# A Mamba and mixture-of-experts layer: W_in's x half multiplied into the convolution's weights in stage 1

## The edit

W_in's x half is no longer applied to the tokens. Stage 1 multiplies it into the convolution's weights: for each tap and each chunk of 128 input channels the product of the transposed x half of W_in with the tap's matrix, 16 results of 128 by 512, two in each of the 8 groups, behind the group's transposes. ScalarE evicts each as the high part, VectorE as the low part. W_in's r half is split into high and low parts in stage 1 too. The convolution's raw weights (4 MB), the transposed x half and the r half (1 MB each) are loaded at the start of stage 1; before, W_in (2 MB) was loaded there and the raw weights at the start of the front. The logits are transposed group by group in stage 1 and no longer all at its end.

In the front xn itself is split into high and low parts, for the next batch while the current one is at W_x. A batch has 28 jobs in a ring of 7 banks: 8 of the convolution, with xn as its input, 8 of the r half in 3 fp32r passes, 4 of W_x, 8 of W_dt. The router's counting matmuls come after the fourth convolution job of the first batch.

```diff
 # stage 1, SyncE
-            eng.dma_start(t.W_in[:, :, :], d["W_in"].rearrange("(c p) n -> p c n", p=P)).then_inc(t.w_in, 16)
+            eng.dma_start(w_xT[:, :, :], d["W_in_xT"].rearrange("(c p) n -> p c n", p=P)).then_inc(cw_in, 16)
+            for k in range(KC):
+                eng.dma_start(conv_raw[:, k, :, :], d["conv_w"][k, :, :].rearrange("(c p) n -> p c n", p=P)).then_inc(cw_in, 16)
+            eng.dma_start(w_r[:, :, :], d["W_in"][:, DIN:2 * DIN].rearrange("(c p) n -> p c n", p=P)).then_inc(wr_in, 16)
 # stage 1, VectorE
+            def low_of_fused(g, i):
+                for j in range(2):
+                    eng.wait_ge(fused_hi, g * 4 + i * 2 + j + 1)
+                    eng.tensor_tensor(t.conv_lo[:, ds(g, 1), i * 2 + j, :].rearrange("p o n -> p (o n)"), pw[j][:, :],
+                                      t.conv_hi[:, ds(g, 1), i * 2 + j, :].rearrange("p o n -> p (o n)").bitcast(F32),
+                                      ALU.subtract).then_inc(fused_lo, 1)
...
+            group(0, 0, None)
+            eng.wait_ge(wr_hi, 1)
+            eng.tensor_tensor(t.wr_lo[:, :, :], w_r[:, :, :], t.wr_hi[:, :, :].bitcast(F32), ALU.subtract).then_inc(wr_lo, 1)
 # stage 1, ScalarE, in group(g, i), behind the copies of the transposes and the store of xnT
+                for j in range(2):
+                    eng.wait_ge(fused, g * 4 + i * 2 + j + 1)
+                    eng.activation(t.conv_hi[:, ds(g, 1), i * 2 + j, :].rearrange("p o n -> p (o n)"), pw[j][:, :],
+                                   ACT.Copy).then_inc(fused_hi, 1)
...
+            def high_of_r():
+                eng.wait_ge(wr_in, 16)
+                eng.activation(t.wr_hi[:, :, :], w_r[:, :, :], ACT.Copy).then_inc(wr_hi, 1)
+            one_behind(eng, group, logits, then=high_of_r)
 # stage 1, TensorE, in group(g, i), behind the transposes
+                eng.wait_ge(cw_in, 80)
+                for j in range(2):
+                    eng.wait_ge(fused_lo, g * 4 + i * 2 + j + 1)
+                    at = (i * 2 + j) * P
+                    for c in range(CC):
+                        last = eng.matmul(pw[j][:, :], w_xT[:, c, at:at + P],
+                                          conv_raw[:, g, c, :],
+                                          start=(c == 0), stop=(c == CC - 1))
+                    last.then_inc(fused, 1)
 # front
-    JOBS = 36
-    RING = 6
+    JOBS = 28
+    RING = 7
 # front, TensorE
-                eng.wait_ge(t.xn_in, b * 16 + 16)
-                for m in range(2 * CC):
-                    for h in range(NH):
-                        o = bank()
-                        for c in range(DC):
-                            last = eng.matmul(o[:, :], t.W_in[:, c, m * P:(m + 1) * P],
-                                              t.xn_b[:, c, h * HALF:(h + 1) * HALF], start=(c == 0), stop=(c == DC - 1))
-                        last.then_inc(bank_full, 1)
-                        q += 1
+                eng.wait_ge(halo, 2)
+                eng.wait_ge(xl_ready, b * DC + DC)
                 for m, h in pieces:
                     o = bank()
-                    if m == 0 and h == 0:
-                        eng.wait_ge(cw_lo, KC * CC)
-                        eng.wait_ge(xl_ready, b * 8 + 8 + 8)
                     for k in range(KC):
-                        for c in range(CC):
-                            for p, (w, x) in enumerate(((conv_hi, xc_hi), (conv_hi, xc_lo), (conv_lo, xc_hi))):
+                        for c in range(DC):
+                            for p, (w, x) in enumerate(((t.conv_hi, xn_hi), (t.conv_hi, xn_lo), (t.conv_lo, xn_hi))):
                                 last = eng.matmul(o[:, :], w[:, k, c, m * P:(m + 1) * P],
                                                   x[:, c, h * HALF + k:h * HALF + k + HALF],
                                                   start=(k == 0 and c == 0 and p == 0),
-                                                  stop=(k == KC - 1 and c == CC - 1 and p == 2))
+                                                  stop=(k == KC - 1 and c == DC - 1 and p == 2))
+                    last.then_inc(bank_full, 1)
+                    q += 1
+                    if q == 4:
+                        with eng.If(b < 1):
+                            rank()
+                for m, h in pieces:
+                    o = bank()
+                    at = KC - 1 + h * HALF
+                    for c in range(DC):
+                        for p, (w, x) in enumerate(((t.wr_hi, xn_hi), (t.wr_hi, xn_lo), (t.wr_lo, xn_hi))):
+                            last = eng.matmul(o[:, :], w[:, c, m * P:(m + 1) * P], x[:, c, at:at + HALF],
+                                              start=(c == 0 and p == 0), stop=(c == DC - 1 and p == 2))
                     last.then_inc(bank_full, 1)
                     q += 1
 # front, ScalarE and VectorE: the parts of the next batch's xn, behind the r half of this one
+            def high(b):
+                eng.wait_ge(t.xn_in, b * 16 + 16)
+                for c in range(DC):
+                    eng.activation(xn_hi[:, c, KC - 1:], t.xn_b[:, c, :], ACT.Copy).then_inc(xh_ready, 1)
...
+            def low(b):
+                for c in range(DC):
+                    eng.wait_ge(xh_ready, b * DC + c + 1)
+                    eng.tensor_tensor(xn_lo[:, c, KC - 1:], t.xn_b[:, c, :], xn_hi[:, c, KC - 1:].bitcast(F32),
+                                      ALU.subtract).then_inc(xl_ready, 1)
```

More of the change, by code:

```diff
@@ L75, in norm_and_route_logits @@
         sem = lambda n: ctx.enter_context(nc.semaphore(n))
-        xnT = sb("xnT", [P, DC, TOKENS])
+        xnT = sb("xnT", [P, DC, 2, HALF])
+        conv_raw = sb("conv_raw", [P, KC, CC, DIN])
+        w_xT = sb("W_in_xT", [P, CC, DM])
+        w_r = t.xn_b[:, 0:2, :].rearrange("p a (c n) -> p (a c) n", n=DIN)
         xin = [sb(f"xin{i}", [P, GT, DM]) for i in range(2)]
@@ L85, in norm_and_route_logits @@
         rs = sb("ln_rstd", [P, GT])
-        lgT = sb("logits_T", [E, TOKENS])
-        plg = [ctx.enter_context(nc.psum_tensor(f"plg{i}", [P, HALF], F32)) for i in range(2)]
+        lgT = sb("logits_T", [E, 2, HALF])
+        plg = ctx.enter_context(nc.psum_tensor("plg", [P, HALF], F32))
+        pw = [ctx.enter_context(nc.psum_tensor(f"pw{i}", [P, HALF], F32)) for i in range(2)]
         ptr = [ctx.enter_context(nc.psum_tensor(f"ptr{i}", [P, HALF], F32)) for i in range(4)]
@@ L101, in norm_and_route_logits @@
         consts = sem("consts1")
+        cw_in = sem("cw_in")
+        wr_in = sem("wr_in")
+        wr_hi = sem("wr_hi")
+        wr_lo = sem("wr_lo")
+        fused = sem("fused")
+        fused_hi = sem("fused_hi")
+        fused_lo = sem("fused_lo")
         ys_filled = sem("ys_filled")
-        zero_row = sb("zero_row", [P, DM])
+        zero_row = t.hot[:, :, :, :].rearrange("p k i e -> p (k i e)")
         x_v = d["x"].rearrange("(g t p) c -> g p t c", p=P, t=GT)
@@ L106, in norm_and_route_logits, with one_behind @@
         block = ctx.enter_context(nc.Block())
-        def one_behind(eng, group, logits):
+        def one_behind(eng, group, logits, then=None):
             group(0, 0)
+            if then:
+                then()
             with eng.Fori(0, NG // 2 - 1) as g:
@@ L138, in _ @@
                 eng.wait_ge(xnT_stored[i], 32)
+            eng.wait_ge(wr_lo, 1)
             eng.dma_start(t.xn_b[:, :, :], d["xnT"][0:1, :, :, :].rearrange("o p c n -> (o p) c n")).then_inc(t.xn_in, 16)
@@ L142, in _, with group @@
         def _(eng):
-            def group(g, i):
+            eng.sem_inc(fused_lo, 2)
+            def low_of_fused(g, i):
[4 more added lines that the diff above has]
+                                      ALU.subtract).then_inc(fused_lo, 1)
+            def group(g, i, low):
                 base = g * (2 * (GT + 6)) + i * (GT + 6)
@@ L154, in group @@
                 eng.tensor_scalar(ve[:, :], mv[:, :, 1], EPS, None, ALU.add).then_inc(var_ready, 1)
+                if low is not None:
+                    low_of_fused(*low)
                 eng.wait_ge(std_ready, g * 2 + i + 1)
@@ L171, in group @@
                                              ALU.subtract, ALU.mult).then_inc(xn_ready, 1)
-            with eng.Fori(0, NG // 2) as g:
-                for i in range(2):
-                    group(g, i)
+            group(0, 0, None)
+            eng.wait_ge(wr_hi, 1)
+            eng.tensor_tensor(t.wr_lo[:, :, :], w_r[:, :, :], t.wr_hi[:, :, :].bitcast(F32), ALU.subtract).then_inc(wr_lo, 1)
+            with eng.Fori(0, NG // 2 - 1) as g:
+                group(g, 1, (g, 0))
+                group(g + 1, 0, (g, 1))
+            group(NG // 2 - 1, 1, (NG // 2 - 1, 0))
+            low_of_fused(NG // 2 - 1, 1)
+            eng.wait_ge(fused_lo, 2 * NG + 2)
+            eng.wait_ge(wr_lo, 1)
         @block.gpsimd
@@ L191, in _ @@
             eng.memset(t.zero_ids[:, :], 0).then_inc(t.const_ready, 1)
-            eng.memset(zero_row[:, :], 0.0).then_inc(t.const_ready, 1)
```

(133 more changed lines are left out.)

## What the kernel has to compute

```python
xn = layernorm(x)                          # (4, 1024, 512)
xz = xn @ W_in                             # W_in (512, 1024)
xc, r = split(xz, 2)                       # x half and r half, 512 each
xconv = causal_conv(xc, conv_w)            # 4 taps, each a full 512 x 512 matrix
xs = xconv + conv_b
u = silu(xs)
dbc = u @ W_x                              # 512 -> 128 + 16 + 16
delta = softplus(dbc[..., :128] @ W_dt + b_dt)
# selective scan over delta, u, B, C, A gives y
out = ((y + u * D) * silu(r)) @ W_out + xs
return x + out + top2_experts(xn, gate_w, w1, w2, w3)   # 8 experts, hidden 1792
```

## Baseline

| what | value |
|---|---|
| median of 3 runs | 3502.57 us (3495.71 to 3507.61) |
| the profiled execution, its own time | 3504.76 us |
| its span in the trace | 3503.3 us |
| TensorE / VectorE / ScalarE busy share of the span | 89% / 67% / 32% |
| stage 1: first transposes at, last logits transposed from | 13.4 us, 103.0 us |
| stage 1, 14 to 58 us: TensorE busy, granted clock, DMA share | 26.97 of 44 us, 0.81, 0.93 (338 GB/s) |
| front: first W_in record, last W_dt record | 122.0 us, 851.2 us |
| 122 to 195 us: granted clock | 0.88 |
| 195 to 302 us: granted clock | 1.00 |
| 851 to 890 us: TensorE busy | 0.83 of 39 us |

### Its profile

How to read it: one execution, slowest core, us unless ns; L and a number is a source line. 1 busy time by engine, 2 the same in 40 slices (tenths; PEclk the granted TensorE clock), 3 DMA queues, 4 the chain that set the end, 5 groups by cost and what they waited for, 6 DMA issues and landing times. The chain is left out here.

```text
span 3503.3 us, 63003 instructions
## 1 busy us (share of the span) xinstructions
PE 3100.9 (89%) x18320; PEld 2593.7 (74%) x18321; DVE 2332.4 (67%) x3017; ACT 1124.5 (32%) x1933; POOL 599.5 (17%) x678
## 2 busy tenths in 40 slices
PE   5698989896699989989979999998999899899469
PEld 3274646564598988889879889897989788798435
DVE  4514141423689688778859887986886888698535
ACT  2203030312334344334334343433343443343200
POOL 0240000000112112211211121121122111122234
PEclk8799999998799999999999999999999999999789
DMA  9212121211668777768677786876777677687789
GB/s 337 106 49 96 51 96 45 91 56 58 203 166 216 201 186 214 190 196 219 166 212 200 180 210 183 224 165 201 181 207 198 180 214 174 202 216 170 196 269 324
DMA packets 298851, 617.36 MB, mean 176 GB/s; under 512 B 25044, under 2 KB 173012, under 8 KB 260088
## 3 DMA queue, kind: packets, MB, share of 16 engines
q0 software_dynamic: 59264, 273.83, 33.1%
q1 hardware_dynamic: 226424, 317.39, 27.7%
q10 hardware_dynamic: 13056, 25.17, 1.9%
HBM read 363.49 MB, written 252.80 MB: 176 GB/s over the span
## 5 line engine op out<-in xcount | busy, mean ns | idle before, releaser
L996 PE MATMUL ph<-x_hi,w_hi 128*128 128x256 f32 x3944 | 1144.4, 290 | 136.9 <-DVE w_lo L1200 58.3
L996 PE MATMUL ph<-x_lo,w_hi 128*128 128x256 f32 x3944 | 1129.3, 286 | 0.0
L996 PE MATMUL ph<-x_hi,w_lo 128*128 128x256 f32 x3944 | 1129.1, 286 | 0.0
L996 PEld LDWEIGHTS ph<-x_hi,w_hi 128*128 128x128 f32 x3944 | 768.4, 195 | 180.2 <-issue 91.3
L996 PEld LDWEIGHTS ph<-x_lo,w_hi 128*128 128x128 f32 x3944 | 769.6, 195 | 12.1
L996 PEld LDWEIGHTS ph<-x_hi,w_lo 128*128 128x128 f32 x3944 | 769.2, 195 | 0.0
L1245 DVE TENSOR_TENSOR_SCAN h_states<-dA,h_states 128x1024 f32<-128x1024 f32 x256 | 585.1, 2286 | 8.4
L1010 PE MATMUL po<-w_hi,h_hi 128*128 128x512 f32 x980 | 390.8, 399 | 24.2 <-DVE h_lo L1226 24.2
L1010 PE MATMUL po<-w_lo,h_hi 128*128 128x512 f32 x980 | 388.1, 396 | 0.0
L1010 PE MATMUL po<-w_hi,h_lo 128*128 128x512 f32 x980 | 383.0, 391 | 0.0
L1082 ACT ACTIVATE h_hi<-hidden 128x256 fp32r<-128x256 f32 x490 | 203.0, 414 | 474.7 <-DVE hidden L1221 471.7
(11 more groups left out here) (182 smaller groups left out, 3703.7 us busy)
## 6 DMA issues: line engine op xcount, KB each, us to landing
bc<-bc_d SPq DMA_DIRECT2D x130, 1024.0 KB, 5.2
ud_d<-h_states POOLq DMA_DIRECT2D x128, 1024.0 KB, 9.5
w_raw<-in_w SPq DMA_DIRECT2D x336, 256.0 KB, 5.3
ys_d<-og POOLq DMA_DIRECT2D x72, 512.0 KB, 6.3
xin<-in_x SPq DMA_DIRECT2D x8, 1024.0 KB, 9.2
xn_d<-xno ACTq DMA_DIRECT2D x8, 1024.0 KB, 10.4
xnT_d<-xnT ACTq DMA_DIRECT2D x8, 1024.0 KB, 8.5
xn_b<-xnT_d SPq DMA_DIRECT2D x4, 2048.0 KB, 9.2
```

Of the source, the lines that this page charges most:

```text
L996: last = eng.matmul(ph[RING4[f]][:, n * SLOTS:(n + 1) * SLOTS], w[f][:, at:at + P], x[:, c, :], start=(n == 0 and c == 0 and p == 0), stop ...
```

## Forecast, written ahead of the run

TensorE was taken to bound the front by nearly back-to-back matmuls, and stage 1 to be a loop of dependences through TensorE, ScalarE and VectorE. Front -201 and stage 1 +80 gave -121, so 3382 us, range 3345 to 3420.

## Measured

Run time went down by 3.6%.

| | before | after |
|---|---|---|
| median | 3505.09 us (3495.71 to 3512.48, 4 runs) | 3379.89 us (3377.51 to 3381.40, 4 runs) |
| span of the profiled execution | 3503.3 us | 3379.7 us |
| stage 1: ScalarE's first instruction of the front | 105.4 us | 183.05 us |
| front: from there to the last batch's first W_dt record | 739.3 us | 534.3 us |
| from there to the end of the span | 2658.6 us | 2662.3 us |

The ratio is 0.9644, with a 95% interval of 0.9618 to 0.9669: 125 us faster. By the spans stage 1 takes 77.6 us more, the front 205.0 us less, and what follows 3.7 us more, together -123.7.

What follows compares the result with a forecast made beforehand.

Steps and rivals of the forecast that it cites:

- a front 201 us shorter: Front: three batches save 48 us each, 144 together, and the first batch saves 57 us.
- a stage 1 80 us longer: Stage 1: longer turns for the product, 20 us more at the start and 5 for the half clock, together +80 us.
- priced the r half at 22.5 us a batch: Front: of W_in only r remains in each batch, 96 passes, 22.5 us, where W_in took about 67 us with waits.
- the r half runs while VectorE ends the silu: Front: r's 22.5 us of passes run while VectorE ends the silu that W_x waits for.
- routing fits under the first convolution jobs: Front, first batch: routing fits under seven banks of convolution; the batch takes an estimated 138 us after 11 to the first convolution.
- little waiting is left in a batch: Front: a batch becomes 134 us of TensorE work, say 135 with waits, 48 us saved.
- Stage 1, the product: Stage 1's loop: 64 matmuls, 128 records, 55 us at the faster rate; each turn goes from 10.9 to about 18 us.
- Stage 1, the start: Start of stage 1: waiting for 5 MB of weights behind the first x and for W_r's split, 20 us more.
- The way to the other side: TensorE's lower clock: stage 1 +165 instead of +80 us, a third of the convolution some +150, near 3615 us; slower 0.03.
- one turn, 10.9 us, for all: Stage 1: from one Sqrt to the next 10.92 us pass, with TensorE, ScalarE and VectorE in turn.
- the 5 us that were added for the half clock: Stage 1: 5 us more for the half clock that stage 1 partly has.
- 11 us between the end of stage 1 and the first convolution: Start of the front: an estimated 11 us to the first convolution, ahead of 138 us for the first batch.

## Afterwards

### Why the prediction was right

The forecast was 3382 us, and 3379.9 was measured; the change was put at -121 us and was -125. It was the sum of a front 201 us shorter and a stage 1 80 us longer, and both parts came out within 4 us (205.0 and 77.6).

- **Main cause.** In the front TensorE sets the time, and the change takes both work and waits from it. A batch went from 181.0 to 132.4 us. W_in needed 128 f32 records of 0.4325 us a batch; now only the r half is left, as 96 fp32r passes of 0.234 us: 131.5 us less over four batches. TensorE's waits in the front went from 71.6 to 8.3 us.
- **Work, shown alone.** The prediction priced the r half at 22.5 us a batch in three passes and took it that nothing hides TensorE's work. With that half alone put back to plain f32 the kernel took 3400.3 us, 20.4 more than the changed kernel, and a batch 137.65 us. The x half's share, 4 x 64 records or 111 us, was not run alone; it is from the rates.
- **Waits, shown alone.** The prediction said that the r half runs while VectorE ends the silu, that routing fits under the first convolution jobs, and that little waiting is left in a batch. With the r half put ahead of the convolution, and the same work, the kernel took 3459.1 us, 79.2 more: TensorE waited 72.3 us in the front instead of 8.3. Of the 64 us that were added, 33.6 went to the r half's evictions (12.0 of them behind the routing in the first batch), 19.8 to the softplus of the batch before and 10.6 to the silu; some 17 us more went to passes at a lower granted clock after these waits. A convolution job of 48 passes lasts 11.2 us, so TensorE asks for the next bank only that often while VectorE ends the batch before; an r job lasts 2.8 us.
- **The seventh bank.** The run with the r half ahead has the seventh bank too and splits the convolution's weights outside the front, so these two alone do not remove the waits; whether the order would do it with six banks was not run. In the changed kernel VectorE has emptied the first batch's last W_dt bank 18.6 us after the second batch's first pass (345.2 and 326.7 us), within two convolution jobs, so by this estimate six banks would have been enough there.
- **Stage 1, the product.** The prediction put the product into the loop that TensorE, ScalarE and VectorE go through for each group of tokens, at its full length. With three quarters of the product left out stage 1 was 43.8 us shorter, against 41.5 by the records; in proportion the whole product costs about 58 of the 77.6 us, an estimate. Stage 1's transfers, 0.90 busy in the kernel before, did not hold it: they were 0.60 busy over the longer turns, and with the quarter of the product a turn fell from 18.6 to 13.3 us with the same bytes to move.
- **Stage 1, the start.** The prediction put it at 20 us for loading the weights and splitting those of the r half. The second group's transposes came 28.8 us later than before; with 7.0 us of that the longer turn, 22 are left for the start. Most of it is the weights: with the first product waiting for the first tap's weights and no longer for all four taps', 15.0 us of it came back.
- **The way to the other side.** The prediction's strongest rival had TensorE at its lower clock through stage 1 and in a third of the convolution. It did not come: the granted clock was 0.87 over six turns of stage 1, against 0.79 before, and 0.98 in the first batch of the front.
- **Sizes that were off.** The prediction took one turn, 10.9 us, for all; the mean of six was 11.6, since part of stage 1 ran at a granted clock of about 0.8, and after the change 18.6 and not 18. A turn grew by 7.0 us against 6.9 for its 16 records of the product at the faster rate, so the 5 us that were added for the half clock do not show. It put 11 us between the end of stage 1 and the first convolution; 8.0 passed. It took the experts as unchanged; the part behind the front took 3.7 us more, and from the last W_dt record to the end between 2648.2 and 2657.0 us passed in six kernels that leave this part alone. The last of these is not explained. The errors are small and partly cancel, so it is in part luck that the total came within about 2 us.

### What to carry to other kernels

Two linear steps with nothing between them can be multiplied once, when the product is reused by every batch: here products that cost some 58 us of stage 1, by estimate, took 111 us of matmuls, by their rates, out of the stage that TensorE bounds. Where TensorE is the bound and its PSUM ring is short, put the long jobs first, so that other engines' tail of the batch before has time to end; the same jobs in the other order cost 79 us. Work added to a loop of dependences was paid here at its full length (7.0 us a turn for 6.9 us of records) though TensorE was idle for part of each turn. A new load should be waited for piece by piece: that took 14.2 us off stage 1, and 20.5 us off the kernel, of which the rest is not explained.

### What the runs showed of the hardware

Three fp32r passes are cheaper than one plain f32 matmul of the same size: an f32 matmul of 128 x 128 by 128 x 512 is two records 0.4325 us apart, 0.865 us, and three passes take 0.70 us; the r half of the first batch alone, from its first record to W_x, took 27.5 us as plain f32 and 22.2 us in three passes.

After waits of 7.3 and 8.3 us TensorE's passes ran at about half their rate for some microseconds. At the front's start in the changed kernel, behind 8.3 us of waiting, the granted clock is 0.50, which is the 1.2 GHz level, and passes of 512 columns start 0.43 us apart (191.63, 192.06, 192.48):

```profile
191.10:194.50 3.40, 3.40 (x8) 2.73 (x9) 3.26 (x36) 0.00 (x0) 0.00 (x0) 0.50 0.68 193
194.50:200.00 5.50, 5.50 (x20) 4.34 (x20) 5.36 (x68) 0.00 (x0) 0.00 (x0) 0.79 0.64 267
```

The Trainium skill, page "TensorE: Matmul & The Clock Gate", Part 1, section "Wait — 56ns, not 53.3ns?", gives 426.7 ns from start to start for 512 columns at 1.2 GHz, and the trace agrees with 0.43 us. For back-to-back matmuls at the 2.4 GHz level it gives 215.7 ns; the passes here, each with a weight load of its own, came every 234 ns at a granted clock of 1.00, and the measurement decides.
